# A GpSimd drain between the last scatter and the additions, in both expert layers of a four-layer decoder

**Profile.** One profiled execution on the slowest core, in us unless ns is written; L12 is line 12 of the kernel. 1 busy time (PEld: TensorE's weight loads), 2 busy tenths in 40 slices (PEclk: granted clock), 3 DMA queues, 4 the chain that ended last, 5 costly groups with the idle time before them and its releaser, 6 DMA issues. The chain is left out here.

```text
span 2058.5 us, 32389 instructions
## 1 busy us (share of the span) xinstructions
PE 1620.4 (79%) x11384; PEld 978.1 (48%) x11422; DVE 1335.2 (65%) x3059; ACT 1006.5 (49%) x1905; POOL 534.8 (26%) x737
## 2 busy tenths in 40 slices
PE   5779848888778999958789999964577777698692
PEld 3546522232465666636444454432344444365582
DVE  4546667888475777765466767767667687565434
ACT  3336525666334454536255555533255565465362
POOL 1110011110134666550200000011434333200375
PEclk8989868999889999979799999985689899898697
DMA  4100022220058888830000000000221120000213
GB/s 116 42 1 2 1 72 62 62 72 21 1 173 304 327 329 326 328 130 1 1 0 1 1 1 1 1 18 1 74 60 39 46 62 11 1 2 17 92 53 84
DMA packets 72185, 151.09 MB, mean 73 GB/s; under 512 B 9682, under 2 KB 56059, under 8 KB 66939
## 3 DMA queue, kind: packets, MB, share of 16 engines
q1 hardware_dynamic: 61851, 136.25, 19.3%
q0 software_dynamic: 4992, 10.23, 1.6%
q10 hardware_dynamic: 5184, 2.55, 0.5%
HBM read 124.46 MB, written 29.26 MB: 75 GB/s over the span
## 5 line engine op out<-in xcount | busy, mean ns | idle before, releaser
L754 DVE TENSOR_REDUCE l1aM<-PS 128x2 f32<-128x1024 f32 x128 | 148.4, 1216 | 35.9 <-PE PS L532 35.8
L163 POOL TENSOR_SCALAR rstd<-MV 128x2 f32<-128x2 f32 (+1 forms) x100 | 30.4, 304 | 496.9 <-DVE MV L131 492.8
L690 ACT ACTIVATE l1aE<-PS 128x1024 f32<-128x1024 f32 x128 | 128.9, 1026 | 19.5 <-PE PS L556 14.5
L754 DVE TENSOR_REDUCE l3aM<-PS 128x2 f32<-128x256 f32 (+3 forms) x128 | 100.1, 818 | 53.7 <-PE PS L534 53.2
L2620 ACT COPY PT<-PS 128x512 f32<-128x512 f32 x128 | 69.2, 589 | 93.3 <-PE PS L2531 93.0
L2710 DVE TENSOR_REDUCE M<-PS 128x1 f32<-128x589 f32 x128 | 92.5, 764 | 26.9 <-PE PS L2520 26.6
L1751 PE MATMUL PS<-WB,H 128*128 128x512 f32 x234 | 109.0, 603 | 0.0
L2626 ACT ACTIVATE E<-PS,M 128x589 f32<-128x589 f32 x128 | 95.9, 763 | 17.6 <-DVE M L2710 17.5
L690 ACT ACTIVATE l3aE<-PS 128x1024 f32<-128x1024 f32 (+3 forms) x128 | 83.6, 706 | 27.8 <-PE PS L558 25.9
L765 DVE SCALAR_TENSOR_TENSOR l3aE<-l3aE,l3aLB 128x2048 f32<-128x2048 f32 (+1 forms) x64 | 92.5, 1487 | 2.1 <-ACT l3aE L690 2.1
L1891 ACT ACTIVATE H<-PS,WB 128x128 f32<-128x128 f32 x156 | 44.6, 368 | 90.2 <-PE PS L1739 90.1
(11 more groups left out here) (670 smaller groups left out, 4328.6 us busy)
## 6 DMA issues: line engine op xcount, KB each, us to landing
WB<-in_experts SPq DMA_DIRECT2D x39, 1286.0 KB
TB<-mixed_tails SPq DMA_DIRECT2D x39, 768.5 KB, 7.0
head_image<-l1aparts SPq DMA_DIRECT2D x48, 128.0 KB, 2.4
head_image<-l3aparts SPq DMA_DIRECT2D x48, 128.0 KB, 2.4
l1aQS<-head_image SPq DMA_DIRECT2D x16, 256.0 KB, 2.7
l1aKS<-head_image SPq DMA_DIRECT2D x16, 256.0 KB, 3.0
l3aQS<-head_image SPq DMA_DIRECT2D x16, 256.0 KB, 2.9
l3aKS<-head_image SPq DMA_DIRECT2D x32, 128.0 KB, 3.1
```

Of the source, the lines that this page charges most:

```text
L690: nc.scalar.activation(E[:, at:at + 2, q0:S], PS[:, bank:bank + 2, q0:S], ACT.Exp, scale=SCALE).then_inc(exp_done, 1)
L754: v.tensor_reduce(M[:, m % 2, qt, 2 * hp:2 * hp + 2], PS[:, bank:bank + 2, 0:kc], AX, ALU.max, negate=True).then_inc(pair_free, 1)
```

**Old kernel.**

| what | before |
| --- | --- |
| median of three runs | 2055.68 us (2054.52 to 2065.17) |
| the profiled execution's own time | 2060.76 us |
| its span | 2058.5 us |
| PE, DVE, ACT, POOL busy | 1620.4, 1335.2, 1006.5, 534.8 us |
| first expert layer: first to last scatter start | 641.7 to 901.0 us |
| last expert layer: first to last scatter start | 1939.0 to 2028.2 us |

**Reference program.**

```python
# L1_ffn: specialised middle parts in six of the eight experts
nx = _ln(x, ln_g, ln_b)
probs = jax.nn.softmax(nx @ router_w, axis=-1)
_, idx = jax.lax.top_k(probs, K)
...
w = w / jnp.sum(w, axis=-1, keepdims=True)
h1 = _gelu(jnp.einsum('th,ehf->etf', nx, up_W) + up_b[:, None, :])
...
out_e = jnp.einsum('etf,efh->eth', h2, down_W) + down_b[:, None, :]
y = jnp.einsum('eth,te->th', out_e, w) + x

# L3_ffn: one shared expert and two chosen ones
shared_out = jnp.einsum('tsh,shd->td', jax.nn.silu(sg) * su, sw2)
logits = xf @ router_w.T + experts_bias
rw, sel = jax.lax.top_k(logits, K)
rw = jax.nn.softmax(rw.astype(jnp.float32), axis=-1).astype(x.dtype)
...
eo = jax.nn.silu(g) * u
moe_out = jnp.einsum('te,teh,ehd->td', cw, eo, w2)
return (moe_out + shared_out).reshape(b, l, d)

x = _layernorm(x + _L1_ffn_ref(x, ...), axis=-1)
...
x = _layernorm(x + _L3_ffn_ref(x, ...), axis=-1)
```

**Patch.** One drain of GpSimd is added in each of the two expert layers. It stands behind the loop that holds the last scatter and ahead of the first `add`. Nothing else changes; the drain at the end of each stage is still there.

```diff
@@ experts_one, GpSimd
                     root(1, m, y_stat, y_root, K1, C1)
                     pool.wait_ge(o_taken, m + 1)
                     disp.scatter(O[:, m % RING, :], m).then_inc(scattered[m % RING], 16)
+            g.drain()
+
             def add(b):
                 pool.wait_ge(weighed, b)
                 pool.wait_ge(doubled, 1)
@@ experts_two, GpSimd
                 if i + XRING < T:
                     pool.wait_ge(x_turned, i + 1)
                     disp.gather(XG[:, i % XRING, :], i + XRING).then_inc(gathered[i % XRING], 16)
+            nc.gpsimd.drain()
+
             def add(b):
                 pool.wait_ge(weighed, b)
                 pool.wait_ge(y_done, b + 1)
```

**Effect.** About level: a run takes 0.37% less time than it did.

| what | before | after |
| --- | --- | --- |
| median, runs of the first comparison | 2058.79 us (13 runs) | 2052.47 us (13 runs) |
| ratio to the kernel before | | 0.9963, 95% interval 0.9949 to 0.9978 |
| span of the profiled execution | 2058.5 us | 2050.4 us |
| its own time | 2060.76 us | 2052.74 us |

The change makes the kernel 0.37% faster (0.22 to 0.51%), which is 7.6 us of 2058.79 (4.5 to 10.5); the two medians lie 6.3 us apart. Of the 13 executions after, one of 3571.79 us is left out of the ratio; the others lie between 2046.37 and 2054.86 us.

What follows compares the result with a forecast made beforehand. It took the barrier ending either expert layer, waiting for GpSimd's drain alone, as the bound. Gains of 4.8 and 3.2 us sum to 8.0: 2055.7 - 8.0 = 2047.7 us; it predicted 2047.8 us, range 2044.5 to 2054.

Steps and rivals of the forecast that it cites:

- The long drain is the price of the indirect DMAs ahead of it, some 6.5 us: At each expert layer's end: some 6.5 us of GpSimd's 7.3 us drain comes from the indirect DMAs ahead of it.
- It is paid once, by the first drain behind the DMAs: In either expert layer: the added drain pays the price, so the drain at the block's end falls to about 0.8 us.
- The rival, that every drain of such a stage is long: Added drain hidden in idle time, last drain stays long: 2055.7 us; no chance of its own given.
- It fits into the idle time of GpSimd, and the additions don't start later: Behind the last scatter: a 6.5 to 7.3 us drain fits into GpSimd's 8.92 and 8.73 us of idle time.
- The barriers then wait for the next slowest engine: Closing barriers: first waits for ScalarE, 925.7 instead of 930.5 (4.8 us); last for SyncE, 2054.2 instead of 2057.4 (3.2 us).
- The time, 2047.8 us: Whole kernel: 2047.8 us predicted, range 2044.5 to 2054; chance 0.84 of a change within 0.5%.
- The way to a slower kernel: Early drain outlasts 8.7 us by some 4 us per layer, last stays 7.3: 2064 us; slower by over 0.5%: chance 0.04.

Runs made afterwards that it cites:

- the repeat: Changed kernel run again, unaltered, against the kernel before: 2053.38 us, ratio 0.9971; in the same comparison, both drains moved behind the additions, run again: 2060.85 us, ratio 0.9992.

**Why the prediction was right.**

The main cause of the measured gain is that GpSimd's drain, which has to settle 78 indirect DMAs (6.4 us beyond GpSimd's last work), was paid at the barrier that closes each expert layer, where all other engines waited for it, and is now paid in 8.7 and 8.9 us in which GpSimd has nothing else to do. The drain at the end of the block fell from 7.3 to 0.94 us. With the same drains behind the additions instead, the kernel took 2057.55 us against 2062.00 before it in one comparison, and 2060.85 against 2060.91 in a second, in which the change took 2053.38. Since runs of one kernel spread over 10 us, the surer figure is that of the traces: from the last scatter to the barrier the first layer takes 29.4 to 29.7 us in the four traces with a late drain and 24.7 to 25.0 us in the four with an early one, and the last layer 29.4 to 29.7 us in five and 26.3 us in three. That is 4.7 and 3.3 us.

- **The long drain is the price of the indirect DMAs ahead of it, some 6.5 us.** Right. It measured 6.4 to 6.5 us beyond the work in front of it in both layers. With a drain put where GpSimd had started no indirect DMA since the drain before and had no work left, it took 0.04 us. The prediction compared the long drain with one of 0.83 us in a stage without such DMAs (1383.4 to 1384.2 us); most of that was the last root, which the drain waits for (1383.47 to 1384.19). The stage behind that one, which starts no such DMAs either, has a drain of 6.17 us (1388.0 to 1394.2 us); it ends 0.1 us behind the reduction across partitions that is GpSimd's last work there (1393.71 to 1394.09). So a long drain alone is no sign of indirect DMAs: the work in front of it has to be taken off first, as the prediction did.
- **It is paid once, by the first drain behind the DMAs.** Right: with a drain directly in front of the block's own, the first took 7.3 us and the second 0.04 us in both layers, and with the change the drain at the end took 0.94 us, until 0.03 us behind the last root. The rival, that every drain of such a stage is long, is out.
- **It fits into the idle time of GpSimd, and the additions don't start later.** Right. The drains ended 2.2 and 2.5 us before the first addition, which came 8.68 and 8.93 us behind the last scatter, where it had come 8.92 and 8.73 us behind it.
- **The barriers then wait for the next slowest engine: 4.8 us gained in the first layer and 3.2 us in the last, 8.0 us in all.** Right in the traces: 4.75 and 3.3 us. With the first layer's drain alone the kernel was 0.23% faster (0.10 to 0.37%), 4.7 us against the 4.8 of the sum; by the medians it was 3.2 us.
- **The time, 2047.8 us.** The forecast, 0.9961 of the kernel before, lies within the interval of the ratio, 0.9963 (0.9949 to 0.9978), and within that of the repeat, 0.9971 (0.9956 to 0.9986). The absolute median, 2052.47 us, is 4.7 us above the forecast, inside its range. Of this, 3.1 us are the starting point: 2055.68 us was a median of three runs, and over 13 the kernel before has 2058.79. The rest is the gain: the medians lie 6.3 us apart in the first comparison and 7.5 in the repeat, and the ratios give 7.6 and 6.0 us. All four are below 8.0, by less than their scatter.
- **The way to a slower kernel, an early drain that waits for transfers in flight and outlasts the idle time, with the last drain still long.** Half of it exists, without the harm. With an additional drain right behind 8 gathers, the last of which took 5.9 us to land, the drain ended 0.3 us after that landing. Behind the last scatter the landing comes 2.2 to 2.3 us after the scatter's start and the settling of 78 DMAs takes 6.4, so the flight is hidden in the drain. The other half, a last drain that stays long, did not come.

What stays open is the price of a whole-program effect below some 3 us: runs of one kernel spread over 10 us, and stages that no change touched differed by 2 us between single traces. One comparison gave 0.998 (0.9964 to 0.9996) for drains that by their trace cost and save nothing; the repeat gave 0.9992. Open too is what GpSimd does in the 6.4 us; the runs show only when they are paid and what they grow with.

**What to carry to other kernels.**

A stage that starts many indirect DMAs from GpSimd owes a settlement to the next drain, and a block's end with its barrier makes every engine wait for it. Look in the sequencer's own rows, which busy time leaves out, for the drain that ends last at each barrier; if GpSimd has idle time between its last such DMA and the end of the stage that is longer than about 0.08 us per DMA, and longer than the last transfer needs to land, a drain there takes the whole bill off the path. It gains only what the drain outlasts the next slowest engine by (here 4.8 and 3.3 of 6.5 us), and placed in a loop that GpSimd paces it costs its full length (4.4 us behind 48 such DMAs).

**What the runs showed of the hardware that was not expected.**

- The drain's length grows with the number of indirect DMAs (128 rows each) since the last drain: net of the work in front of it 2.5, 3.9, 5.8 and 6.4 us for 30, 48, 70 and 78 of them, 0.082 to 0.083 us each. It makes no difference over what time they were started (78 over 294 us and 78 over 100 us both gave 6.4 us) or how long ago they landed: some 20 us behind the last scatter it was 6.5 us, right behind it 6.4.
- The debt isn't worked off while GpSimd computes or idles. In the kernel before, 8.7 to 8.9 us of idle time and 13 us of additions and roots lay between the last scatter and the drain, and the drain still took its full length.
- A drain seems to wait for transfers in flight too, by one drain alone: behind 8 gathers it took 5.3 us, until 0.3 us after the last had landed. The Trainium skill, Perfetto Trace Analysis, section "DMA Instruction — SWDGE (GPSIMD)", says that the profiled end of such an instruction is when its descriptors are written and not when the data has moved. By that a wait for the data has to appear somewhere else than in the instruction, and the trace agrees: the instruction ended after 0.94 us, the landing came after 5.9 us, and the time between was in the drain.
